# A transformer pair on one core: two of 16 folded heads behind the router, and the combine inside the attention's block

### What is the reference?

```python
def reference(x, ctx_512, ...):                    # x (4, 512, 512), ctx_512 (4, 512, 128)
    x = x + A(ctx_512, layernorm(x), Wq, Wk, gamma)  # top-30% mask of a similarity, sigmoid, symmetrised, mixed with layernorm(x)
    x = x + moe(layernorm(x))                      # 8 experts, top 2 of a softmax, silu gate, plus a shared expert
    x = x + latent_attention(layernorm(x), ctx_512)  # 16 heads
    x = x + ffn(layernorm(x))                      # silu gate, 512 -> 2048 -> 512
    return x

# latent_attention: only products of its weights are needed later
    q_hk = (hidden_q @ Wq.T).reshape(b, s, H, K)
    q_big = einsum('bshk,hkq->bshq', q_hk, w_kc_q)
    q_r = einsum('bshq,hqr->bhsr', q_big, W_qr)
    k_r = einsum('bld,hdr->bhlr', kv_rope, W_kr)
    attn = softmax(einsum('bhsr,bhlr->bhsl', q_r, k_r))
    ctx_c = einsum('bhsl,bld->bhsd', attn, kv_rope)
    out = einsum('bhsd,hkd->bshk', ctx_c, w_kc_kv).reshape(b, s, H * K) @ Wo.T
```

### What does the change do?

Three things. The 16 heads are dealt 4, 4, 4, 2 to the four steps and 2 to the shared expert of the last batch, behind the router; the loads of expert weights on the SyncE queue come one head earlier. `stage_combine` is gone: its work is at the head of `stage_attention`'s block, with its tiles in the space of `keep.wvo`, and keys 0 and 1 are placed between its transposes. The later parts of the load of `wqc` wait for the gathers, the load of `wvo` waits for the transposes, and the loads of later `kvs` count on the semaphore of `wvo`.

```diff
+    HEADS = [range(0, 4), range(4, 8), range(8, 12), range(12, 14), range(14, H)]
+    STEP = [b for b, hs in enumerate(HEADS) for _ in hs]
...
-                if h in (12, 13, 14):
-                    expert_load(sp, e_raw, s_eraw, d["w13_e"], d["w2_e"], h - 12)
+                if h in (11, 12, 13):
+                    expert_load(sp, e_raw, s_eraw, d["w13_e"], d["w2_e"], h - 11)
...
# tensor, first block; scalar and vector alike
-                folded(h + 1)
+                if len(hs) == 4:
+                    folded(hs[1])
                 up(f, 2)
...
-                folded(h + 2)
+                folded(hs[-2] if len(hs) == 4 else hs[1])
...
-            pe.wait_ge(s_plo, H)
             chosen = both[:, :, :].rearrange("p t e -> p (t e)")
...
             for p in range(2, 6):
                 gate(f, p)
+                if p == 3:
+                    folded(HEADS[B][0])
+                if p == 5:
+                    folded(HEADS[B][1])
                 up(f, p)
+                if p == 3:
+                    folded_query(HEADS[B][0])
+                if p == 5:
+                    folded_query(HEADS[B][1])
...
# stage_attention
+        room = keep.wvo[:, :, :, :].rearrange("p h l n -> p (h l n)").bitcast(FP32)
+        y0 = [[room[:, (2 * n + c) * D:(2 * n + c + 1) * D] for c in range(2)] for n in range(NT)]
+        xn0 = [room[:, (2 * NT + n) * D:(2 * NT + n + 1) * D] for n in range(NT)]
+        psX = [psT[0], psT[1], psO[0], psO[1]]
...
# sync
+            wqc_back(sp, keep, scratch, 0, 2, s_w)
+            for n in range(NT):
+                sp.wait_ge(s_y0[n], 32)
+            wqc_back(sp, keep, scratch, 2, H // 2, s_wqc)
+            sp.wait_ge(s_xt0, NT)
             sp.dma_start(keep.wvo[:, :, :, :].rearrange("p h l n -> p h (l n)"),
                          scratch.wvo[:, :, :].rearrange("h p n -> p h n")).then_inc(s_wvo, 16)
...
# tensor
-            keys(0)
-            pe.wait_ge(s_klo, 1)
+            for n in range(NT):
+                pe.wait_ge(s_xn0, n + 1)
+                for k in range(KD):
+                    last = nc.tensor.transpose(psX[n][:, k * P:(k + 1) * P], xn0[n][:, k * P:(k + 1) * P], keep.ident[:, :])
+                last.then_inc(s_xt0, 1)
+                if n == 1:
+                    pe.wait_ge(s_w, 64)
+                    keys(0)
+                if n == 2:
+                    pe.wait_ge(s_klo, 1)
+                    keys(1)
+            pe.wait_ge(s_klo, 2)
+            pe.wait_ge(s_lo0, NT)
             queries(0, 0, 12)
-            pe.wait_ge(s_qlo, 1)
-            keys(1)
...
# vector
-            keys(0)
+            add0(0, 0)
+            v.drain()
+            add0(0, 1)
+            stats0(0)
+            for n in range(NT):
+                if n + 1 < NT:
+                    add0(n + 1, 0)
+                v.wait_ge(s_std0, n + 1)
+                nc.vector.reciprocal(xrstd[:, n:n + 1], xstd[:, n:n + 1])
+                v.drain()
+                nc.vector.tensor_scalar(xn0[n], keep.x[:, n, :], xmv[:, n, 0:1], xrstd[:, n:n + 1], ALU.subtract,
+                                        ALU.mult).then_inc(s_xn0, 1)
+                if n + 1 < NT:
+                    add0(n + 1, 1)
+                    stats0(n + 1)
+                if n > 0:
+                    low0(n - 1)
+                if n in (1, 2):
+                    keys(n - 1)
+            low0(NT - 1)
             queries(0)
-            keys(1)
...
# build
-            stage_combine(nc, keep, scratch)
```

More of the change, by code:

```diff
@@ L426, in _ @@
             for h in range(H):
-                b, hh = h // NT, h % NT
+                b, hh = STEP[h], h - HEADS[STEP[h]].start
                 if hh == 0 and b >= 1 and b + 1 < B:
@@ L610, in _ @@
             for b in range(B):
-                f, h, more = b - 1, 4 * b, b + 1 < B
+                f, hs, more = b - 1, HEADS[b], b + 1 < B
                 scores(f)
@@ L614, in _ @@
                 silu(f, 0)
-                wc_out(h)
+                wc_out(hs[0])
                 if b == 0:
                     piece(0)
-                prepared(h)
+                prepared(hs[0])
                 if more:
@@ L630, in _ @@
                 silu(f, 2)
-                wc_out(h + 1)
+                if len(hs) == 4:
+                    wc_out(hs[1])
                 if b == 0:
@@ L634, in _ @@
                 hidden(f, 1)
-                prepared(h + 1)
+                if len(hs) == 4:
+                    prepared(hs[1])
                 if more:
@@ L645, in _ @@
                 hidden(f, 2)
-                wc_out(h + 2)
+                wc_out(hs[len(hs) // 2])
                 silu(f, 4)
                 hidden(f, 3)
-                prepared(h + 2)
-                wc_out(h + 3)
+                prepared(hs[len(hs) // 2])
+                if len(hs) == 4:
+                    wc_out(hs[3])
                 silu(f, 5)
                 hidden(f, 4)
-                prepared(h + 3)
+                if len(hs) == 4:
+                    prepared(hs[3])
                 hidden(f, 5)
@@ L671, in _ @@
                 hidden(f, p - 2)
+                if p == 4:
+                    wc_out(HEADS[B][0])
+                    prepared(HEADS[B][0])
                 silu(f, p)
+            wc_out(HEADS[B][1])
             hidden(f, 4)
             hidden(f, 5)
+            prepared(HEADS[B][1])
         @block.vector
@@ L868, in _ @@
             for b in range(B):
-                f, h = b - 1, 4 * b
+                f, hs = b - 1, HEADS[b]
                 probed(b, 0)
@@ L876, in _ @@
                 hidden(f, 0)
-                folded_low(h)
+                folded_low(hs[0])
                 if b == 1:
@@ L888, in _ @@
                 hidden(f, 2)
-                folded_low(h + 1)
+                if len(hs) == 4:
+                    folded_low(hs[1])
                 if b == 0:
@@ L895, in _ @@
                 eights(b, (2, 3))
-                folded_low(h + 2)
+                folded_low(hs[len(hs) // 2])
                 picked(b)
@@ L899, in _ @@
                 masked(b)
-                folded_low(h + 3)
+                if len(hs) == 4:
+                    folded_low(hs[3])
                 v.wait_ge(s_xs, 4 * b + 4)
@@ L1024, in _ @@
                 hidden_low(f, p - 1)
+                if p == 4:
+                    folded_low(HEADS[B][0])
             hidden_low(f, 5)
+            folded_low(HEADS[B][1])
             for t in range(NT):
@@ L1048, in folded @@
                 upto(pe, s_plo, h)
-                upto(pe, s_s8, h // 4)
-                if h % 4 < 2:
-                    upto(pe, s_lo, 4 * (h // 4))
+                b = STEP[h]
+                if b < B:
+                    upto(pe, s_s8, b)
+                else:
+                    pe.wait_ge(s_place, 1)
+                if h < HEADS[b].start + 2:
+                    upto(pe, s_lo, 4 * b)
                 for t in range(Q3):
@@ L1074, in turned @@
                 if n < 2:
-                    pe.wait_ge(s_plo, 4 * b + 3 + n)
+                    pe.wait_ge(s_plo, HEADS[b].stop - 1 + n)
                     upto(pe, s_lo, 4 * b)
@@ L1099, in scores @@
                 pe.wait_ge(s_gate, 1)
-                pe.wait_ge(s_plo, 4 * f + 4)
+                pe.wait_ge(s_plo, HEADS[f].stop)
                 for n in range(NT):
@@ L1162, in _ @@
             for b in range(B):
-                f, h, more = b - 1, 4 * b, b + 1 < B
+                f, hs, more = b - 1, HEADS[b], b + 1 < B
                 scores(f)
                 gate(f, 0)
-                folded(h)
+                folded(hs[0])
                 up(f, 0)
-                folded_query(h)
+                folded_query(hs[0])
                 if more:
@@ L1173, in _ @@
                 gate(f, 2)
-                folded(h + 1)
+                if len(hs) == 4:
+                    folded(hs[1])
                 up(f, 2)
-                folded_query(h + 1)
+                if len(hs) == 4:
+                    folded_query(hs[1])
                 if more:
@@ L1184, in _ @@
                 up(f, 3)
-                folded(h + 2)
+                folded(hs[-2] if len(hs) == 4 else hs[1])
                 bad_sum(b)
                 gate(f, 4)
-                folded_query(h + 2)
+                folded_query(hs[-2] if len(hs) == 4 else hs[1])
                 up(f, 4)
-                folded(h + 3)
+                if len(hs) == 4:
+                    folded(hs[3])
                 gate(f, 5)
-                folded_query(h + 3)
+                if len(hs) == 4:
+                    folded_query(hs[3])
                 up(f, 5)
@@ L1747, in wqc_back @@
                  scratch.wqc[start:end, :, :].rearrange("h p r -> p h r")).then_inc(sem, 16)
[L1750 to L1828, removed]
@@ L1864, in stage_attention @@
         s_y = sc.sem("at_y_loaded")
-        s_wqc, s_wvo, s_kvs = keep.s_wqc, sc.sem("wvo_back"), sc.sem("kvs_back")
+        s_wqc, s_wvo = keep.s_wqc, sc.sem("wvo_back")
```

(72 more changed lines are left out.)

### Where does the old version spend its time?

How to read it: one execution, slowest core, us unless ns; L and a number is a source line. 1 busy time by engine, 2 the same in 40 slices (tenths; PEclk the granted TensorE clock), 3 DMA queues, 4 the chain that set the end, 5 groups by cost and what they waited for, 6 DMA issues and landing times. The chain is left out here.

```text
span 1843.2 us, 28919 instructions
## 1 busy us (share of the span) xinstructions
PE 1682.9 (91%) x10260; PEld 834.5 (45%) x10261; DVE 1076.0 (58%) x2341; ACT 699.5 (38%) x1417; POOL 476.6 (26%) x537
## 2 busy tenths in 40 slices
PE   5599998499999658999999999999899999999999
PEld 2344444266566323444444444444344444444444
DVE  6888886222222268878878887788564333334332
ACT  5334423122222246665666666666331111111000
POOL 3010111577787423234224322222000000000000
PEclk7599999799999869999999999999899999999999
DMA  6353560555545540001001001000101000000001
GB/s 199 101 175 106 177 205 22 191 184 177 170 164 166 183 153 24 1 13 36 1 1 36 13 1 70 2 1 1 47 23 46 24 23 23 24 0 1 1 35 58
DMA packets 68426, 132.61 MB, mean 72 GB/s; under 512 B 15184, under 2 KB 25808, under 8 KB 66768
## 3 DMA queue, kind: packets, MB, share of 16 engines
q1 hardware_dynamic: 56832, 88.25, 14.2%
q0 software_dynamic: 11472, 42.74, 7.1%
HBM read 88.75 MB, written 42.21 MB: 71 GB/s over the span
## 5 line engine op out<-in xcount | busy, mean ns | idle before, releaser
L1930 POOL TENSOR_SCALAR p<-p,rinv 128x512 f32<-128x512 f32 x256 | 184.8, 734 | 424.1 <-DVE rinv L2136 424.1
L2073 ACT ACTIVATE p<-psS,nmx 128x512 f32<-128x512 f32 x256 | 173.5, 682 | 137.5 <-DVE nmx L2140 137.4
L2145 DVE TENSOR_TENSOR pT<-psT,pT 128x512 f16<-128x512 f32 x256 | 174.8, 683 | 43.6 <-ACT pT L2066 43.6
L1605 ACT ACTIVATE f_silu<-f_psG 128x512 f32<-128x512 f32 x64 | 38.2, 597 | 398.2 <-PE f_psU L155 398.2
L1649 DVE SCALAR_TENSOR_TENSOR f_silu<-f_psU,f_silu 128x512 f32<-128x512 f32 x64 | 44.3, 691 | 219.1 <-ACT f_silu L1605 219.1
L2066 ACT ACTIVATE pT<-psT 128x512 f16<-128x512 f32 x256 | 138.9, 595 | 79.3 <-PE psT L1973 76.5
L2140 DVE TENSOR_REDUCE nmx<-psS 128x1 f32<-128x512 f32 x256 | 163.8, 681 | 3.7 <-PE psS L1959 1.8
L1959 PE MATMUL psS<-K,Q 64*128 64x512 f16 x768 | 106.5, 383 | 1.0 <-ACT p L2073 1.0
L1973 PE MATMUL psT<-ident,p 64*128 64x64 f32 x2048 | 92.3, 230 | 16.0 <-DVE pT L2145 16.0
L1973 PEld LDWEIGHTS psT<-ident,p 64*128 64x128 f32 x2048 | 75.5, 140 | 67.6 <-issue 60.0
L153 PE MATMUL f_psG<-xT_later,f_w 128*128 128x512 f16 x256 | 98.0, 383 | 7.5 <-DVE f_w L1582 7.5
(11 more groups left out here) (324 smaller groups left out, 3584.8 us busy)
## 6 DMA issues: line engine op xcount, KB each, us to landing
e_raw<-in_w_e POOLq DMA_DIRECT2D x18, 768.0 KB, 4.6
expert_inputs<-zeros SPq DMA_DIRECT2D x8, 1280.0 KB, 6.3
e_x<-expert_inputs SPq DMA_DIRECT2D x39, 256.0 KB, 2.8
expert_outputs<-e_y SPq DMA_DIRECT2D x39, 256.0 KB, 2.0
f_raw<-in_w SPq DMA_DIRECT2D x9, 1024.0 KB, 4.8
e_raw<-in_w_e SPq DMA_DIRECT2D x6, 768.0 KB, 6.5
x<-in_x SPq DMA_DIRECT2D x4, 1024.0 KB, 6.3
r_wo<-in_woT SPq DMA_DIRECT2D x16, 256.0 KB, 3.4
```

The costliest lines, as they stand in the source:

```text
L1930: nc.gpsimd.tensor_scalar(p32[n % 2][h][:, :], p32[n % 2][h][:, :], rinv[:, n % 2, h:h + 1], 1.0, ALU.mult, ALU.mult).then_inc(s_norm, 1)
L2073: nc.scalar.activation(p32[i][h][:, :], psS[h][:, :], ACT.Exp, bias=nmx[:, i, h:h + 1], accum_out=rsum[:, i, h:h + 1]).then_inc(s_exp, 1)
L2145: nc.vector.tensor_tensor(half_of(n, part, 1), turned_half(part), half_of(n, part, 0), ALU.subtract).then_inc(s_tlo, 1)
```

### How fast was the old version?

| what | value |
|---|---|
| median of three runs | 1845.08 us |
| the profiled execution's own time | 1844.95 us |
| its span in the profile | 1843.2 us |
| TensorE (PE) busy | 1682.9 us, 91% |
| TensorE weight loads (PEld) | 834.5 us, 45% |
| VectorE (DVE) busy | 1076.0 us, 58% |
| ScalarE (ACT) busy | 699.5 us, 38% |
| GpSimd (POOL) busy | 476.6 us, 26% |
| mean granted TensorE clock | 0.954 |

### What was predicted before the run?

TensorE and VectorE were taken to alternate in pacing the fourth step, and keys to stand alone between combine and first query product. 4.5 + 4.3 = 8.8 us off 1845.1 gave 1836.3 us, range 1831 to 1842.

### Faster or slower?

Run time stayed within half a per cent, down by 0.26%.

| | before | after |
|---|---|---|
| median of 20 runs each | 1844.33 us | 1839.15 us |
| lowest to highest | 1840.23 to 1853.35 | 1836.41 to 1843.14 |
| ratio, with its 95% interval | | 0.9974 (0.9966 to 0.9981) |
| profiled execution: time, span | 1844.95, 1843.2 us | 1839.14, 1837.4 us |
| mean granted TensorE clock | 0.954 | 0.957 |

The kernel became 0.26% faster, about 4.8 us. The prediction said 1836.3 us (1831 to 1842): the direction holds and the time is inside the range; the gain is a little over half of the 8.8 us that were forecast.

A forecast was written before the change was run, and what follows sets the result against it.

The forecast's parts named there:

- The fourth step, said to shorten by about 4.5 us: First block's last batch step: two heads leave, so it shortens about 4.5 us on either engine, bringing router and scatter earlier.
- The two heads behind the router, said to cost nothing: Behind the router: two heads cost TensorE about 5 us, hidden in its 20.5 us wait for the first expert tile.
- the forecast's slow case: Two heads' loads and stores delay the scatter about 8 us, combine gains nothing: near 1849 us; slower by over 0.2%, chance 0.06.
- The combine, 4.3 us: Attention's start: with one block, both keys run inside the combine; counted as 4.3 us saved.
- Taking the two keys and the block's boundary off the end: Between combine and first scores: removes 2.85 + 0.75 us of keys and about 0.7 us of block boundary.
- the boundary: Between the combine's block and the attention's: most of a block's boundary goes, about 0.7 us.
- the keys inside the combine are roughly paid for by the reordered adds: In the combine: two added VectorE key roundings are roughly offset by adds filling its waits for the square root.

### Why was the prediction right in direction and too large in size?

The measured outcome is 0.26% faster (0.9974, 0.9966 to 0.9981), about 4.8 us, where 8.8 us had been forecast in two halves: 4.5 us from taking two heads' folding out of the fourth step, 4.3 us from the combine in the attention's block. The gain comes from both: the fourth step is 1.8 us shorter, and from the combine's first add to the first scores the kernel takes 2.8 us less. These shares rest on stretches in the profiles. Over the whole time the heads alone measured 0.9988 (0.9976 to 1.0) and the combine alone 0.999 (0.9976 to 1.0004), and neither is clear of no change by itself.

**The fourth step, said to shorten by about 4.5 us: the step that failed.** It was counted as the removed work of either engine, 4.5 us on both. VectorE did lose that work: about 2.0 us at the first vacated slot and 2.4 us at the second (idle time 1.25 us and low halves). But the step shortened by 1.8 us only (54.3 and 54.6 us with four heads, 52.7 to 52.8 in five profiles with two). The missing 2.6 us are three new delays of VectorE, of a little under 1 us each:
- ahead of the fifth gate product the program has a small sum product that waits for VectorE's count. With the second fold gone TensorE comes to it early and stands idle 5.07 us (before: not there, but 3.06 us ahead of the fold in front of it). The low clock behind the idle time is not new: it lasted 6.8 us before (from 254.5) and 6.9 us in the change (from 255.4). But now all of the fifth gate product falls into it: 4.95 us for 4.18, where the next takes 2.6. So the low halves of the remaining fold start only 1.3 us earlier, counted from the start of the step, while VectorE is 2.0 us ahead, and it idles 1.15 to 1.35 us in front of them where it idled 0.2 to 0.5.
- VectorE reads a failure flag (it loads one number into a register and branches on it). The gap at this read is 1.8 to 2.0 us for 1.03.
- one of the four mask operations takes 1.64 us for 0.74.

With the sum put behind the fifth up product the first two went (the gap at the flag was 1.03 us), 1.7 us up to the masks; but TensorE then idled 7.19 us ahead of the transposes, ran them at a granted clock of 0.50, and 1.0 us came back: 52.0 us for 52.7. So TensorE's wait was part of the loss, and to move it is no cure.

What holds the flag's read stays open. With the store of a pair of heads moved away from it, the gap was still 2.00 us, so that store is not the cause. The load into the register itself (`TENSOR_LOAD` in the trace) took 0.30 to 0.31 us with four heads in the step and with the sum put later, and 1.08 to 1.28 us in the other five kernels. The DMA engines moved 357 and 98 GB/s during the short ones and 385 to 410 GB/s during the long ones; in the third step, where all eight kernels show 401 to 414 GB/s, it took 0.90 to 1.05 us. Heavy transfers are thus a likely cause: by the new deal of heads a store of zeros and an expert load are issued next to each other just ahead of the read (263.83 and 264.31; before, the expert load alone at 263.69). But in one second step a load at 390 GB/s took only 0.31 us, and no run moved these transfers alone.

The slow mask is in all six kernels with two heads in that step and in neither with four. ScalarE copies the hidden rows behind its sixth silu, which waits for the sixth gate product. With the second fold gone from ahead of that product the silu starts at 268.64 instead of 270.19 and the copy at 269.44 instead of 270.69, so GpSimd's subtraction of the rows starts at 270.15, amid VectorE's masks of 269.32 to 272.95, and takes 1.59 us for 1.15; before, it started at 271.39, in the 1.25 us in which VectorE waited. The Trainium skill, page "SBUF — State Buffer", section "Who interferes with whom", has it that a VectorE instruction with two SBUF inputs and a GpSimd instruction that reads SBUF contend for a port that one of them holds alone. The masks have two SBUF inputs, and two other VectorE operations with two such inputs agree: the 64-column rounding `st_k` took 1.13 us at 241.12, while GpSimd's subtraction ran from 241.02 to 242.17, and 0.21 us at 265.62, when GpSimd was idle; and in the kernel with the later sum the operation that writes `rest` took 1.16 us for 0.68 at 260.13, beside a subtraction from 259.59 to 260.75. No run moved the subtraction alone, so this is argued from the rows, not shown by an experiment.

**The two heads behind the router, said to cost nothing: right within half a microsecond.** TensorE's wait for the first expert tile fell from 20.5 to 16.4 us. From the step's statistics to the places (the tokens' rows in expert order) it took 32.5 to 33.0 us in the six kernels with the heads there, and 33.0 us in the two without. From the places to the first tile it took 49.7 to 50.1 us for 49.3 and 49.6: the traffic beside the scatter cost about 0.5 us, not the 8 us of the forecast's slow case.

**The combine, 4.3 us: the mechanism was there, the size too large.** From the first add to the first scores it took 28.2 and 28.7 us in a block of its own and 25.0 to 26.1 in the attention's block, 2.8 us less. Taking the two keys and the block's boundary off the end was to give 2.85, 0.75 and 0.7 us: from the combine's last rounding to the first scores it took 9.7 and 10.2 us before and 5.9 to 6.9 us in the attention's block, 3.5 us less; the boundary, a term for which no row was given, was 0.2 us of it (3.16 and 2.93 us to the first query product). That the keys inside the combine are roughly paid for by the reordered adds missed by 0.7 us: the chain from the first add to the last rounding grew from 18.5 to 19.2 us. Two larger sizes stand behind this. With the keys put back behind the combine, in the one block, that chain took 16.1 us. So the new order, where the next tile's first add fills the wait for the root and stands between dependent operations, brings 2.4 us, of which 1.4 are the four waits of 0.36 us; and the two keys, each waiting for ScalarE's copy (0.86 us recorded) besides the 0.69 us rounding, cost 3.1 us. To the first scores that kernel took 26.3 us, so the keys' place is worth about 0.6 us in all. This rests on one profile, and the five with the keys inside spread over 1.1 us.

Beyond the sum, the gathers seemed to land some 0.8 us earlier, with a large load issued behind them. With the load ahead of them the first add came 12.6 to 13.3 us after the last copy in three kernels, with it behind 11.6 to 12.7 in five, and the ranges overlap: this is not shown.

### What carries over to other kernels?

Taking work off two engines that take turns shortens a step only as far as the next fixed wait in each one's order allows: look for the semaphore that the relieved engine reaches next, and who sets it. An engine that gets ahead of its partners idles, and TensorE can pay for that again at the lower clock; another may start an operation earlier and land on a busy neighbour. In a chain of short dependent operations, interleaving the next tile's independent one was worth 2.4 us here, and moving whole work items into the chain about 0.6.

### What did the runs show of the hardware?

- The same kernel's stages vary by chance more than this change is worth: the expert tiles, with equal work, took 243.4 to 249.4 us in eight profiles, and the kernel before 1840.2 to 1853.4 us in 20 runs. Short stretches repeat to 0.1 us (52.70, 52.71, 52.73, 52.75, 52.79 for the fourth step).
- TensorE's clock in the fourth step of the change: 5.07 us idle, then a granted clock of 0.51 for 5 us and 1.00 after 262.4 us. Before, after 3.06 us idle, it was low up to 261.3 us. Windows of the change, then one of before:
```profile
252.00:257.40 5.40, 0.33 (x3) 0.04 (x2) 4.81 (x17) 0.74 (x2) 1.15 (x1) 0.82 0.42 115
257.40:262.40 5.00, 5.00 (x14) 1.93 (x15) 4.78 (x8) 0.00 (x0) 0.00 (x0) 0.51 0.00 2
262.40:270.00 7.60, 7.60 (x41) 3.92 (x41) 4.20 (x13) 3.18 (x7) 1.15 (x1) 1.00 0.74 239
...
258.00:262.30 4.30, 4.30 (x16) 1.75 (x16) 4.08 (x7) 0.00 (x0) 0.00 (x0) 0.61 0.63 166
```
The Trainium skill, page "TensorE: Matmul & The Clock Gate", section "What's actually happening", calls the throttled state the default that activity releases; these rows agree, with 1.2 GHz after the idle time and 2.4 GHz once TensorE has been busy.
- VectorE's load of one number from SBUF into a register (`TENSOR_LOAD`) took 0.31 to 1.28 us in the same program. The long ones of the third and fourth step fell beside 385 to 414 GB/s of DMA transfers; the first step's took 0.55 us beside 15 to 25 GB/s, so traffic is not all of it.
